# A three-stage graph network: other engine orders and a third bank in the gated stage, a bias copied into PSUM and roots for six pairs in the mean layers

**Profiler page.** How to read it: one execution, slowest core, us unless ns; L and a number is a source line. 1 busy time by engine, 2 the same in 40 slices (tenths; PEclk the granted TensorE clock), 3 DMA queues, 4 the chain that set the end, 5 groups by cost and what they waited for, 6 DMA issues and landing times. The chain is left out here.

```text
span 2988.0 us, 58078 instructions
## 1 busy us (share of the span) xinstructions
PE 2705.6 (91%) x15107; PEld 2220.0 (74%) x15107; DVE 2463.3 (82%) x8574; ACT 2335.2 (78%) x5452; POOL 1872.7 (63%) x1764
## 2 busy tenths in 40 slices
PE   5777761999999999999998899999997899999997
PEld 2444441888888888888886788888886688888886
DVE  7999971777777777777776688888887699999998
ACT  0467671888888888888887588888888588888888
POOL 7677776655555555555552766666662788888883
PEclk8889995999999999999999899999999999999999
DMA  5234341455555555555553566666664688888886
GB/s 150 80 128 135 126 137 50 140 165 164 164 162 161 162 161 163 164 164 164 163 162 132 168 202 208 200 200 206 202 200 141 211 284 285 283 284 284 284 284 213
DMA packets 314088, 548.20 MB, mean 183 GB/s; under 512 B 78809, under 2 KB 81670, under 8 KB 313633
## 3 DMA queue, kind: packets, MB, share of 16 engines
q1 hardware_dynamic: 233654, 438.90, 44.6%
q0 software_dynamic: 76832, 103.25, 12.4%
q10 hardware_dynamic: 3274, 2.32, 0.5%
HBM read 389.65 MB, written 231.65 MB: 208 GB/s over the span
## 5 line engine op out<-in xcount | busy, mean ns | idle before, releaser
L1384 POOL DMA_INDIRECT C_nb<-rows,row_of_src x392 | 502.8, 1283 | 120.9 <-issue 106.4
L1384 POOL DMA_INDIRECT B_nb<-rows,row_of_src x392 | 394.4, 1006 | 228.2 <-PE psum L1398 159.3
L1088 POOL DMA_INDIRECT mb<-rows,row_of_dst x392 | 398.5, 1016 | 128.4 <-issue 121.3
L1095 POOL DMA_INDIRECT slots_src<-entry_src,places_src x196 | 199.7, 1019 | 386.6 <-DVE places_src L1273 376.2
L1127 PE MATMUL psum<-w_sb,ht 128*128 128x256 f32 x1568 | 394.6, 381 | 0.0
L1419 PE MATMUL psum<-wt_sb,B_ht 128*128 128x256 f32 x1568 | 392.8, 380 | 0.0
L1419 PE MATMUL psum<-wt_sb,C_ht 128*128 128x256 f32 x1568 | 392.8, 380 | 0.0
L1145 PE MATMUL psum<-w_sb,r 128*128 128x256 f32 x1568 | 371.1, 380 | 3.3 <-ACT r L1188 3.3
L1145 PEld LDWEIGHTS psum<-w_sb,r 128*128 128x128 f32 x1568 | 283.0, 190 | 34.2 <-ACT r L1188 3.8
L1127 PEld LDWEIGHTS psum<-w_sb,ht 128*128 128x128 f32 x1568 | 270.4, 193 | 43.7 <-issue 0.3
L1419 PEld LDWEIGHTS psum<-wt_sb,C_ht 128*128 128x128 f32 x1568 | 267.3, 190 | 45.4
(11 more groups left out here) (243 smaller groups left out, 7064.8 us busy)
## 6 DMA issues: line engine op xcount, KB each, us to landing
xb<-in_x_dram SPq DMA_DIRECT2D x195, 256.0 KB, 2.9
x_rows<-x1b SPq DMA_DIRECT2D x195, 256.0 KB
rows<-h2b SPq DMA_DIRECT2D x195, 256.0 KB
B_hb<-rows SPq DMA_DIRECT2D x195, 256.0 KB, 3.9
rows<-B_y SPq DMA_DIRECT2D x195, 256.0 KB, 2.5
C_hb<-rows SPq DMA_DIRECT2D x195, 256.0 KB, 4.2
C_xb<-x_rows SPq DMA_DIRECT2D x195, 256.0 KB, 3.7
out_dram<-C_res SPq DMA_DIRECT2D x195, 256.0 KB, 4.2
```

What stands on the lines that cost most here:

```text
L1088: pool.indirect_dma_start(out=mb[k % MR][:, j, :], out_offset=None, in_=msg_rows, in_offset=bass.IndirectOffsetOnAxis(ap=row_of[:, 2 * k + ...
L1095: pool.indirect_dma_start(out=slots, out_offset=bass.IndirectOffsetOnAxis(ap=places[:, n:n + 1], axis=0), in_=entry[:, n, :], in_offset=No ...
L1384: pool.indirect_dma_start(out=nb[k % R][:, j, 0:D], out_offset=None, in_=table, in_offset=bass.IndirectOffsetOnAxis(ap=row_of[:, 2 * k + j ...
```

**Old kernel.**

| | gated stage, 1000 to 1550 us | first mean layer, 1750 to 2200 us | last mean layer, 2400 to 2900 us |
|---|---|---|---|
| time of a pair, from two starts of one matmul | 5.70 us | 3.26 us | 3.26 us |
| TensorE busy | 542.8 of 550 us | 450.0 of 450 us | 500.0 of 500 us |
| VectorE busy | 431.9 us | 393.6 us | 494.0 us |
| ScalarE busy | 489.7 us | 382.5 us | 425.4 us |
| GpSimd busy | 294.1 us | 278.1 us | 404.9 us |
| busy share of the DMA engines | 0.51 | 0.66 | 0.89 |

**Computes.**

```python
h = relu(layernorm(x))
# gated stage
msg  = relu(h[src] + edge_emb)
aggr = segment_sum(msg, dst)
h1 = (h + aggr) @ w1 + b1
h1 = layernorm(h1) * ln_g + ln_b
x  = x + relu(h1) @ w2 + b2
# two mean layers on h = relu(layernorm(x))
neigh = h[col]; agg = segment_sum(neigh, row); deg = max(count(row), 1)
z  = (h + agg / deg) @ W.T + b
h  = silu((z - mean(z)) * rsqrt(var(z) + EPS) * g + beta)      # twice, with W0 and W1
out = x + h
```

**Patch.** In the gated stage three engines get another order, and the first product has three PSUM banks instead of two. In the mean layers the bias is held as f32 over all lanes and copied into the product's PSUM bank by ScalarE; the bank is opened once with a matmul of zeros, and the products add to what is there. A group has six pairs instead of three; the lag of the last scaling goes from 10 to 13, and `u` gets 12 buffers. In the edge stage, the two biases are loaded in this form and centred, and are no longer split.

```diff
 # edge stage
-        names = ("b1", "bb0", "bb1")
+        names = ("b1",)
-        centred_biases = [(raw[n][:, :], n) for n in ("bb0", "bb1")]
+        centred_biases = [(wide[n][:, f * D:(f + 1) * D], f"{n}_{f}") for n in ("bb0", "bb1") for f in range(2)]
...
 # gated stage
-        ht_ps, h1_ps, o_ps, zt_ps = banks[0:2], banks[2:4], banks[4:6], banks[6]
+        ht_ps, h1_ps, o_ps, zt_ps = banks[0:2], banks[2:5], banks[5:7], banks[7]
...
                 def first(k):
                     pe.wait_ge(ht_ready, k + 1)
-                    wait(pe, z_ready, k - 1)
+                    wait(pe, z_ready, k - 2)
...
-                in_order(K, [(2, turn_and_sum), (5, second), (4, turn), (2, first)])
+                in_order(K, [(2, first), (4, turn), (1, turn_and_sum), (5, second)])
...
-                in_order(K, [(4, z_out), (1, h_out), (2, ht_out), (7, h2_out), (4, put_b2), (4, r_out), (0, root, STEPS)])
+                in_order(K, [(2, ht_out), (5, put_b2), (4, z_out), (1, h_out), (7, h2_out), (4, r_out), (0, root, STEPS)])
...
-                in_order(K, [(LH, stats_h), (6, residual), (1, read_rank), (LX, stats_x), (LY, stats_y),
-                             (1, one_hot), (0, aggregate, STEPS), (1, place), (0, factors, STEPS)])
+                in_order(K, [(LH, stats_h), (LX, stats_x), (6, residual), (LY, stats_y), (1, one_hot),
+                             (0, aggregate, STEPS), (2, place), (1, read_rank), (0, factors, STEPS)])
...
 # mean layers
-    R, G = 6, 3
+    R, RU, G, SC = 6, 12, 6, 13
-        u = ring("u", R, [P, 512])
+        u = ring("u", RU, [P, 512])
+        zero = sb("zero", [P, 512], BF16)
...
                 def layer(k):
                     pe.wait_ge(ht_ready, k + 1)
-                    wait(pe, ss_done, k - 1)
+                    pe.wait_ge(seeded, k + 1)
                     for j in range(2):
-                        part = z_ps[k % 2][:, j * D:(j + 1) * D]
-                        pe.matmul(part, ones16[:, :], bias[:, :], start=True, stop=False)
                         for f in range(2):
-                            last = pe.matmul(part, ht[k % 2][:, f, j, :], w[:, f, :], start=False, stop=(f == 1))
+                            last = pe.matmul(z_ps[k % 2][:, j * D:(j + 1) * D], ht[k % 2][:, f, j, :], w[:, f, :],
+                                             start=False, stop=True, skip_group_check=True)
                     last.then_inc(z_done, 1)
+
+                pe.wait_ge(zeroed, 1)
+                for b in z_ps:
+                    last = pe.matmul(b[:, :], ones16[:, :], zero[:, :], start=True, stop=True)
+                last.then_inc(opened, 1)
...
+                def seed(k):
+
+                    wait(act, ss_done, k - 1)
+                    act.activation(z_ps[k % 2][:, :], bias_wide[:, :], ACT.Copy).then_inc(seeded, 1)
+
                 act.wait_ge(ss_set, 2)
-                in_order(K, [(4, ht_out), (SC + 1, silu), (7, root), (6, square)])
+                act.wait_ge(opened, 1)
+                in_order(K, [(4, ht_out), (SC + 1, silu), (7, root), (6, square), (4, seed)])
...
-                    in_order(K, [(0, load), (9, load_residual), (15, store)])
+                    in_order(K, [(0, load), (12, load_residual), (18, store)])
                 else:
-                    in_order(K, [(0, load), (14, store)])
+                    in_order(K, [(0, load), (17, store)])
```

More of the change, by code:

```diff
@@ L19 @@
 NO_LANE = 512
-SC = 10
 NO_ROW = 1 << 20
@@ L108, in program @@
         w_sb = {n: keep(n + "_sb", [P, 2, D], F32) for n in ("w1", "w2", "wt0", "wt1")}
-        bias3 = {n: keep(n + "_3", [P, D], BF16) for n in ("b1", "bb0", "bb1")}
+        bias3 = {n: keep(n + "_3", [P, D], BF16) for n in ("b1",)}
         lng_sb = keep("lng_sb", [P, 2], F32)
@@ L112, in program @@
         wide = {n: keep(n + "_wide", [P, (1 if n[0:4] == "beta" else 2) * D], F32)
-                for n in ("g0", "beta0", "g1", "beta1", "b2")}
+                for n in ("g0", "beta0", "g1", "beta1", "b2", "bb0", "bb1")}
         lane_of = {side: keep(f"lane_of_{side}", [P, NT], F32) for side in ("dst", "src")}
@@ L139, in program @@
         crowded_tiles(nc, "B", "src", EC, crowd, iota, lane_of, row_of, rows[0:MR + N, :], 0, banks)
-        mean_block(nc, "B", N, PAIRS, TAIL, iota, ident, ones16, eps, w_sb["wt0"], bias3["bb0"],
+        mean_block(nc, "B", N, PAIRS, TAIL, iota, ident, ones16, eps, w_sb["wt0"], wide["bb0"],
                    wide["g0"], wide["beta0"], lane_of["src"], row_of["src"], rdeg, h2_rows, rows[0:MR + N, :], None, y_rows, psum)
@@ L143, in program @@
         crowded_tiles(nc, "C", "src", EC, crowd, iota, lane_of, row_of, rows, N, banks)
-        mean_block(nc, "C", N, PAIRS, TAIL, iota, ident, ones16, eps, w_sb["wt1"], bias3["bb1"],
+        mean_block(nc, "C", N, PAIRS, TAIL, iota, ident, ones16, eps, w_sb["wt1"], wide["bb1"],
                    wide["g1"], wide["beta1"], lane_of["src"], row_of["src"], rdeg, y_rows, rows, x1_rows, out, psum)
@@ L308, in edge_stage @@
         sets += [(wide[n][:, j * D:(j + 1) * D], a[n].partition_broadcast(P))
-                 for n, j in (("b2", 0), ("b2", 1), ("g0", 0), ("g0", 1), ("beta0", 0), ("g1", 0), ("g1", 1),
+                 for n, j in (("bb0", 0), ("bb0", 1), ("bb1", 0), ("bb1", 1), ("b2", 0), ("b2", 1), ("g0", 0), ("g0", 1), ("beta0", 0), ("g1", 0), ("g1", 1),
                               ("beta1", 0))]
-        CLEARED_BY_DVE = 3 + 3 + 2
+        CLEARED_BY_DVE = 1 + 3 + 2
         with nc.Block() as block:
@@ L1121, in first @@
                     pe.wait_ge(ht_ready, k + 1)
-                    wait(pe, z_ready, k - 1)
+                    wait(pe, z_ready, k - 2)
                     for j in range(2):
-                        to = h1_ps[k % 2][:, j * D:(j + 1) * D]
+                        to = h1_ps[k % 3][:, j * D:(j + 1) * D]
                         pe.matmul(to, ones16[:, :], bias3["b1"][:, :], start=True, stop=False)
@@ L1181, in z_out @@
                     wait(act, zt_done, k - 1)
-                    normalise(k + LH, GH, ACT.Identity, z[k % 2], h1_ps[k % 2], z_ready)
+                    normalise(k + LH, GH, ACT.Identity, z[k % 2], h1_ps[k % 3], z_ready)
                 def r_out(k):
@@ L1223, in stats_h @@
                     dve.wait_ge(h1_done, k + 1)
-                    take_stats(k + LH, GH, h1_ps[k % 2])
+                    take_stats(k + LH, GH, h1_ps[k % 3])
                 def stats_y(k):
@@ L1280, in _, with mean_block @@
                 dve.tensor_copy(row_of_src[:, :], both[:, :, 1])
-def mean_block(nc, name, N, K, TAIL, iota, ident, ones16, eps, w, bias, g_wide, b_wide, lane_of, row_of, rdeg,
+def mean_block(nc, name, N, K, TAIL, iota, ident, ones16, eps, w, bias_wide, g_wide, b_wide, lane_of, row_of, rdeg,
                own_rows, table, residual_rows, result, psum):
     last_layer = residual_rows is not None
-    R, G = 6, 3
+    R, RU, G, SC = 6, 12, 6, 13
     WIDE = D if last_layer else D + 1
@@ L1331, in mean_block @@
         z_done = sem("z_done")
+        zeroed = sem("zeroed")
+        opened = sem("opened")
+        seeded = sem("seeded")
         ss_set = sem("ss_set")
@@ L1460, in silu @@
                     act.activation(y[k % R][:, :], v[k % 2][:, :], ACT.Silu).then_inc(y_ready, 1)
+                def seed(k):
+                    wait(act, ss_done, k - 1)
+                    act.activation(z_ps[k % 2][:, :], bias_wide[:, :], ACT.Copy).then_inc(seeded, 1)
                 act.wait_ge(ss_set, 2)
-                in_order(K, [(4, ht_out), (SC + 1, silu), (7, root), (6, square)])
+                act.wait_ge(opened, 1)
+                in_order(K, [(4, ht_out), (SC + 1, silu), (7, root), (6, square), (4, seed)])
             @block.vector
             def _(dve):
+                dve.memset(zero[:, :], 0.0).then_inc(zeroed, 1)
                 for m in range(2):
@@ L1501, in by_gain @@
                 def by_gain(k):
-                    wait(dve, v_ready, k - R + 1)
+                    wait(dve, v_ready, k - RU + 1)
                     dve.wait_ge(z_done, k + 1)
-                    dve.tensor_tensor(u[k % R][:, :], z_ps[k % 2][:, :], g_wide[:, :], ALU.mult).then_inc(u_ready, 1)
+                    dve.tensor_tensor(u[k % RU][:, :], z_ps[k % 2][:, :], g_wide[:, :], ALU.mult).then_inc(u_ready, 1)
                 def invert(k):
@@ L1522, in scale @@
                         m = 2 * (k % G) + j
-                        last = dve.scalar_tensor_tensor(out=v[k % 2][:, half], in0=u[k % R][:, half],
+                        last = dve.scalar_tensor_tensor(out=v[k % 2][:, half], in0=u[k % RU][:, half],
                                                         scalar=rs[k // G % 2][:, m:m + 1], in1=b_wide[:, :],
```

**Predicted.** TensorE was taken to set the pace in the gated stage and first mean layer, VectorE and GpSimd's gathers to fill the last. 2991 - 45 - 28 - 5 + 7 = 2920 us, 8 in 10 between 2890 and 2955.

**After the run.** Faster: a run takes 2.3% less time than it did.

The changed kernel takes 2922.26 us (median of four, 2920.8 to 2926.54) against 2990.09 us: a ratio of 0.9774, with a 95% interval of 0.9759 to 0.979. The profiled execution has a span of 2919.9 us.

The account below looks back on a forecast made before the run.

Parts of the forecast that it names:

- The gated stage: Gated stage: TensorE's wait for ScalarE's copy of the transposed sums goes, 0.23 us a pair over 196 pairs, 45 us.
- terms of the mean layers: Mean layers: first layer gains 28 us, last no more than 5 us, draining three more pairs costs about 7 us.
- their longer drain: Ends of both mean layers: draining three more pairs at the end of each layer gives back about 7 us.
- the sum being done one step earlier: Gated stage: the new order does the sum one step earlier, so ScalarE's copy is ready; 45 us expected.
- VectorE's filled wait: Gated stage: VectorE's wait for the root, 1.24 us, is filled with the rank work; no gain of its own stated.
- The removed bias matmuls: Mean layers: two bias matmuls a pair at 0.11 us of TensorE each, at most 43 us a layer.
- the lumps of ScalarE's table loads: First mean layer: ScalarE's work comes in lumps, so about 3.12 us a pair against TensorE's 3.04.
- its own terms, 2.88 + 0.59 - 0.43: First mean layer, ScalarE a pair: 2.88 us before, 0.59 copy added, 0.43 table loads given back; stated as 3.02 us.
- the step: Last mean layer: VectorE busy 494 of 500 us, GpSimd's gathers already fill the pair at 3.2 us; at most 5 us gained.
- The prediction's strongest way to a slower kernel: Mean layers: bias copy behind a table load holds up the product, 3.5 us a pair, about 3044 us; slower 0.03.

**Why the prediction was right, and where it was not.**

The prediction was 2920 us with a range of 2890 to 2955 and a chance of 0.95 for faster; 2922.26 us was measured. The gated stage came out as forecast. That the total is within 3 us is partly luck, since terms of the mean layers missed in opposite directions: the first layer was put at 28 us and gave 12.1, the last at 5 and gave 12.2, and their longer drain was put at 7 us and cost 3.7.

**The main cause is the gated stage: 46.5 of the 68 us.** Before the change TensorE's first product of each pair waited for ScalarE's copy of the transposed sums (48.2 us of waits in 900 us). With the sum one step earlier on TensorE, and the copy ahead of the normalisations on ScalarE, this wait is gone from the profile; TensorE is busy 399.99 of 400 us, and a pair takes 5.44 us instead of 5.70. The prediction had 0.23 us a pair and 45 us, taken as the gap between what the matmuls stream and the time of a pair. This size held.

**What makes the copy ready is told only in part.** The prediction put it down to the sum being done one step earlier. But the sum was not what was late: in the trace before the change ScalarE started the copy 1.6 us after TensorE had finished the sum, behind a wait of 0.62 us for VectorE's factors and two normalisations. The copy had to move ahead of these on ScalarE, into that wait, and the sum had to be a step earlier so that it was there by then: with TensorE's old order put back, ScalarE waited 1.94 us a pair for it. With TensorE's old order alone put back the kernel took 3230.89 us, with ScalarE's old order alone 3230.32 us, both 7.02 us a pair, and with two banks instead of three for the first product 3061.37 us, 6.14 us a pair. All are slower than the kernel before, at 2992 us. The third bank was not mentioned in the prediction at all; it is worth 139 us here.

**VectorE's filled wait is no part of the gain.** The prediction mentioned that work on the ranks of the edges now fills VectorE's wait for the root. With that work put back ahead of the aggregation of the statistics, the gated stage took 1074.4 us against 1075.1, and TensorE stayed busy for 400 of 400 us. VectorE's whole order of before was not put back, so it stays open whether its other moves are needed.

**First mean layer: right mechanism, a size missed.** Forecast were 3.12 us a pair and 28 us; measured 3.19 us a pair and 12.1 us. The removed bias matmuls were worth what was said: plain pairs take 3.03 us, 0.22 less than before. The term that failed is the lumps of ScalarE's table loads, put at 0.08 us a pair above TensorE's 3.04; they cost 0.16. It was not ScalarE's mean that was too low: the prediction had it at 3.02 us a pair (its own terms, 2.88 + 0.59 - 0.43, give 3.04), and the trace gives 2.91. That is 2.40 us for a plain pair and a sixth of the 3.04 us that the root and the two table loads add to a group of six pairs. But these 3.04 us come in two consecutive pairs, and the bias copy stands at the end of each pair's work, just ahead of the product that needs it. With two buffers only part is absorbed: one pair in six takes 3.81 us, its neighbours 3.14 and 3.11, nearly 1.0 us lost a group. With groups of three pairs and the bias copy kept, ScalarE was busy 394 of 400 us, a pair took 3.40 us, and the kernel 3013.86 us, slower than before the change.

**Last mean layer: the step was wrong.** The prediction held that it could gain no more than 5 us, since GpSimd's gathers with 1.30 us each and 0.3 us between them already filled the pair, and VectorE was busy 494 of 500 us. It gained 12.2 us, as much as the other layer, with 19.16 us a group of six pairs. The gather's length was no fixed cost: it fell to a mean of 1.16 us, with GpSimd waiting for TensorE for 34.1 of 400 us. VectorE's busy share was no floor at the old pace of 3.26 us either: after the change its bodies started 3.11 us apart from one pair to the next without a wait between them. That is still above TensorE's 3.03 us in plain pairs, so VectorE has little left to give in this layer. Before the change TensorE set the pace there: with the bias matmuls back and roots for six pairs the layer took 645.1 us, as before.

**The larger groups and the copy need each other.** With the bias matmuls kept and only the groups enlarged, a mean layer took as long as before, 645.4 us; ScalarE only waited longer for TensorE (116.8 us of 400). With the copy and groups of three, the first mean layer took 29 us longer than before. Only both together gained.

**Draining.** Three more pairs at the end of each layer were put at 7 us for both; the stretches behind the last products grew by 0.8 and 2.9 us.

The prediction's strongest way to a slower kernel, ScalarE holding up the product at 3.5 us a pair, is close to what happened with roots for three pairs (3.40 us). With six, ScalarE held up one pair in six.

The Trainium skill, in "ScalarE: Activation LUTs", section "What ACT_TABLE_LOAD costs", puts a switch at 1283 ns for the load and about 1380 ns for a drain, 2.66 us in all. This trace agrees on the load, 1.28 us, but not on the whole: the two switches of a group add 1.63 us, root included, and 1.41 us. The measurement decides here.

The Trainium skill, in "PSUM — Partial Sum Buffer", section "PSUM: the matmul accumulator", says that a write of ScalarE leaves the bits that steer accumulation alone, so that a later matmul adds to it only where they are set, as an earlier matmul leaves them; that is what the opening matmul of zeros is for. No run here left it out.

**What to carry to other kernels.**

When the busiest engine has one regular hole, look for the work that ends it, and see what that work stands behind in its own engine's order; move it into a time in which that engine waits, and its input one step ahead on the engine that makes it. Then ask which buffer now lives a step longer, and give it one more before the order is judged. Moving work from a full engine to one with room pays only if the receiver keeps up in its worst pair and not just on average: count the lumps (table loads) between two uses of the same buffer. A helper engine whose instructions just fill the period isn't thereby a limit: their length need not be fixed, and what an engine needs is read from the starts of its instructions where it waits for nothing.

**What the runs showed of the hardware.**

- The gathers of GpSimd, with no change to them, had no fixed length in the last mean layer: 1.30 us on average before the change (a pair of 3.26 us, DMA share 0.89), 1.16 us after it (3.19 us, 0.91), and 1.13 us with the bias copy and groups of three pairs (3.40 us, 0.87). With the bias matmuls and groups of six they took 1.31 us (3.26 us, 0.90). In the first mean layer they took 1.01 us both before and after (DMA share 0.66 and 0.67). So their length goes neither with the time of a pair nor with the group's size; the shorter gathers came with the bias copy, and what stretches them was not tried and stays open.
- After a wait for ScalarE's copy, a group of eight matmuls of the product took 1.97 us instead of 1.89, and the next plain pair was 0.08 us late: a stalled product costs a little more than its wait.
